# Path weights made between relus, second-convolution relus moved up, and the last 64 keys held twice

## The edit

Three things are changed. (1) ACT makes the rows of `path_w` of blocks 0 and 1 ahead, and those of blocks 2 and 3 between its relus of chunk 1, each block ahead of the first relu of the block before; the loads of the second chunk's staged rows are issued ahead of the bias rows. (2) In the second convolution the first relus of image pair 0 stand ahead of ACT's copies of setup weights, those of pair 1 behind them. (3) The 25 tiles of keys are now all of 128, and the last holds the last 64 keys twice; in it the low part of the values stands in the lower rows of `v_hi`, so that one matmul gives high x high and low x high, and `v_lo` holds the values again over zeros for high x low: four matmuls instead of six in the last `pv` of each stage. For this the last 64 keys are written twice (small extra copies of ACT and DVE once per image), the values' inputs are loaded twice, and POOL takes half of the low parts `xp_lo` of image 0.

```diff
+NMT = -(-PIX // PART)
+MT = [PART] * NMT
+LAST = NMT - 1
+TAIL = PIX - LAST * PART
+TWICE = slice(PIX, PIX + TAIL)
...
@@ sync
             load_staged(0, 0)
             load_x(0, 0)
+            load_staged(0, 1)
             sp.wait_ge(bias_ready, 1)
...
-            for b in range(1, SUMS):
+            for b in range(2, SUMS):
                 load_staged(0, b)
...
@@ gpsimd
-                pool.wait_ge(y1_act, 2 * min(j + 2, NCH) - 1 + u % 2)
+                pool.wait_ge(y1_act, 2 * u + 2 if j == 0 else 2 * min(j + 2, NCH) - 1 + u % 2)
...
+            for j in range(NCH):
+                i = j % XP_RING
+                pool.wait_ge(xp_hi_done, j + 1)
+                pool.tensor_tensor(xp_lo[i][:, 1], xp_f[:, j, 1], xp_hi[i][:, 1].bitcast(F32),
+                                   ALU.subtract).then_inc(xp_split_two, 1)
...
-                    m = MT[i]
+                    m = PART if i < LAST else TAIL
...
@@ scalar
-            for count, src, hi, _ in setup_parts:
-                act.wait_ge(setup_mm, count)
-                A(hi, src, ACT.Copy).then_inc(setup_hi, 1)
...
             for j in range(2):
-                for q in range(2):
-                    relu_one(j, q)
+                relu_one(j, 0)
+            for count, src, hi, _ in setup_parts:
+                act.wait_ge(setup_mm, count)
+                A(hi, src, ACT.Copy).then_inc(setup_hi, 1)
...
+            for j in range(2):
+                relu_one(j, 1)
...
-            for p in range(BPATHS):
-                path_row(1, p)
-            for g in range(1, BLOCKS):
-                for p in range(BPATHS):
+            def path_rows(g):
+
+                for p in range(BPATHS if g else 0):
                     path_row(0, g * BPATHS + p)
-                for p in range(HALF_BLOCK):
+                for p in range(HALF_BLOCK if g else BPATHS):
                     path_row(1, g * BPATHS + p)
+
+            for g in range(2):
+                path_rows(g)
...
                 for k, p in enumerate(BY_ACT):
+                    if isinstance(n, int) and n == FIRST_BY_ACT and p // BPATHS > BY_ACT[k - 1] // BPATHS and k:
+                        if p // BPATHS + 1 < BLOCKS:
+                            path_rows(p // BPATHS + 1)
                     act.wait_ge(z_act_done, n * N_ACT + k + 1)
...
             def v_high(b, i):
                 m = MT[i]
                 act.wait_ge(v_done, NMT * (b + 1) + i + 1)
+                if i == LAST:
+                    A(v_lo[0:TAIL, i], v_out(i)[0:TAIL], ACT.Copy).then_inc(v_twin_done, 1)
                 A(v_hi[0:m, i], v_out(i), ACT.Copy).then_inc(v_hi_done, 1)
...
@@ vector
-                dve.tensor_tensor(xp_lo[i][:, :, :], xp_f[:, j], xp_hi[i][:, :, :].bitcast(F32),
+                dve.tensor_tensor(xp_lo[i][:, 0], xp_f[:, j, 0], xp_hi[i][:, 0].bitcast(F32),
                                       ALU.subtract).then_inc(xp_split, 1)
...
-                m = MT[i]
+                rows = slice(0 if i < LAST else TAIL, PART)
                 dve.wait_ge(v_hi_done, NMT * (b + 1) + i + 1)
-                dve.tensor_tensor(v_lo[0:m, i], v_out(i), v_hi[0:m, i].bitcast(F32),
-                                  ALU.subtract).then_inc(v_lo_done, 1)
+                dve.tensor_tensor((v_lo if i < LAST else v_hi)[rows, i], v_out(i)[rows],
+                                  v_hi[rows, i].bitcast(F32), ALU.subtract).then_inc(v_lo_done, 1)
...
@@ tensor, pv
-                    ins = products(ps[:, BANK_O + k, 0:CHUNK],
-                                   [(v_hi[0:m, i, c], p_hi[0:m, r]),
-                                    (v_hi[0:m, i, c], p_lo[0:m, r]),
-                                    (v_lo[0:m, i, c], p_hi[0:m, r])],
-                                   first=i == 0, last=i == NMT - 1)
+                    pairs = [(v_hi[:, i, c], p_hi[:, r]), (v_hi[:, i, c], p_lo[:, r]),
+                             (v_lo[:, i, c], p_hi[:, r])]
+                    if i == LAST:
+                        pairs = [(v_hi[:, i, c], p_hi[:, r]), (v_lo[:, i, c], p_lo[:, r])]
+                    ins = products(ps[:, BANK_O + k, 0:CHUNK], pairs, first=i == 0, last=i == LAST)
```

More of the change, by code:

```diff
@@ L57 @@
 FIRST_STEADY = 4
+FIRST_BY_ACT = 1
 LEFT = [HALF_DVE + d // 2 for d in range(3, N_DVE, 2)]
 assert len(LEFT) == N_ACT
-MT = [PART] * 23 + [96, 96]
-NMT = len(MT)
-MOFF = [sum(MT[:i]) for i in range(NMT)]
+NMT = -(-PIX // PART)
+MT = [PART] * NMT
+MOFF = [i * PART for i in range(NMT)]
+LAST = NMT - 1
+TAIL = PIX - LAST * PART
+TWICE = slice(PIX, PIX + TAIL)
+assert 2 * TAIL == PART
 QSUB = CHUNK // 4
@@ L250, in conv_attention_kernel @@
     cursor[0] = l0_base
-    t_hi = place("t_hi", [PART, HALVES, PIX], F32R)
-    t_lo = place("t_lo", [PART, HALVES, PIX], F32R)
+    t_hi = place("t_hi", [PART, HALVES, PIX + TAIL], F32R)
+    t_lo = place("t_lo", [PART, HALVES, PIX + TAIL], F32R)
     v_hi = place("v_hi", [PART, NMT, CIN], F32R)
@@ L388, in conv_attention_kernel @@
     xp_split = sem("xp_split")
+    xp_split_two = sem("xp_split_two")
     proj_done = sem("proj_done")
@@ L402, in conv_attention_kernel @@
     t_lo_done = sem("t_lo_done")
+    v_twin_done = sem("v_twin_done")
+    v_zeroed = sem("v_zeroed")
+    tail_hi_done = sem("tail_hi_done")
+    tail_lo_done = sem("tail_lo_done")
     v_done = sem("v_done")
@@ L610, in load_values @@
                 for t, spill in ((xv_hi, hi_spill), (xv_lo, lo_spill)):
-                    sp.dma_start(t[q % 2][:, :, 0:w].bitcast(F32),
-                                 spill[:, :, b * PIX + at:b * PIX + at + w])\
-                      .then_inc(xv_loaded[q % 2], 16)
+                    if q == VGROUPS - 1:
+                        for side in range(0, PART, TAIL):
+                            sp.dma_start(t[q % 2][:, :, side:side + TAIL].bitcast(F32),
+                                         spill[:, :, b * PIX + at:b * PIX + at + TAIL])\
+                              .then_inc(xv_loaded[q % 2], 16)
+                    else:
+                        sp.dma_start(t[q % 2][:, :, 0:w].bitcast(F32),
+                                     spill[:, :, b * PIX + at:b * PIX + at + w])\
+                          .then_inc(xv_loaded[q % 2], 16)
             def load_next(n):
@@ L637, in _ @@
                 sp.wait_ge(xp_split, j + 1)
+                sp.wait_ge(xp_split_two, j + 1)
                 for t, spill in ((xp_hi, hi_spill), (xp_lo, lo_spill)):
@@ L943, in _ @@
                         .then_inc(proj_hi, 1)
+                    if j == NCH:
+                        A(t_hi[:, h, TWICE], ps[:, u % SRING, CHUNK - TAIL:CHUNK], ACT.Copy)\
+                            .then_inc(tail_hi_done, 1)
             def evac_out(g):
@@ L965, in t_high @@
                 A(t_dst(t_hi, u), ps[:, u % SRING, 0:CHUNK], ACT.Copy).then_inc(t_hi_done, 1)
+                if T_ORDER[u // 2] == NCH - 1:
+                    A(t_hi[:, u % 2, TWICE], ps[:, u % SRING, CHUNK - TAIL:CHUNK], ACT.Copy)\
+                        .then_inc(tail_hi_done, 1)
             def v_high(b, i):
@@ L1253, in _, with tail_low @@
             dve.sem_inc(bn4_ready, 1)
+            dve.wait_ge(xp_normed, 1)
+            dve.memset(v_lo[TAIL:PART, LAST].bitcast(F32), 0.0).then_inc(v_zeroed, 1)
+            def tail_low(h, u, b):
+                dve.wait_ge(tail_hi_done, HALVES * b + h + 1)
+                dve.tensor_tensor(t_lo[:, h, TWICE], ps[:, u % SRING, CHUNK - TAIL:CHUNK],
+                                  t_hi[:, h, TWICE].bitcast(F32), ALU.subtract)\
+                    .then_inc(tail_lo_done, 1)
             for j in range(NCH + 1):
@@ L1271, in _ @@
                     dve.wait_ge(proj_hi, u + 1)
+                    if j == NCH:
+                        tail_low(h, u, 0)
                     dve.tensor_tensor(t_lo[:, h, px], ps[:, u % SRING, 0:CHUNK],
@@ L1335, in t_low @@
                 dve.wait_ge(t_hi_done, T_UNITS * b + u + 1)
+                if T_ORDER[u // 2] == NCH - 1:
+                    tail_low(u % 2, u, b + 1)
                 dve.tensor_tensor(t_dst(t_lo, u), ps[:, u % SRING, 0:CHUNK],
@@ L1573, in _ @@
                 pe.wait_ge(xp_split, j + 1)
+                pe.wait_ge(xp_split_two, j + 1)
                 for h in range(HALVES):
@@ L1582, in _ @@
             pe.wait_ge(proj_lo, T_UNITS + USLACK)
+            pe.wait_ge(v_zeroed, 1)
             def query(t, slot, k):
@@ L1602, in qk @@
                               (t_lo[:, k, keys], xh)]
+                if i == LAST:
+                    pe.wait_ge(tail_lo_done, HALVES * (b + 1))
                 products(ps[0:MT[i], i % SRING, 0:CHUNK], pairs).then_inc(qk_done, 1)
@@ L1621, in v_of @@
                 if i % VGROUP == 0:
-                    count = (VGROUPS + 1 - q % 2) // 2
-                    pe.wait_ge(xv_loaded[q % 2], 2 * 16 * (count * (b + 1) + q // 2 + 1))
+                    last = VGROUPS - 1
+                    count = (VGROUPS + 1 - q % 2) // 2 + (q % 2 == last % 2)
```

(4 more changed lines are left out.)

## The computation

```python
# layer 0: x (4, 256, 56, 56) -> same shape; 32 paths of 4 channels each
y = einsum('bchw,kc->bkhw', x, w1) + b1;  y = relu(bn(y))      # 256 -> 128 channels
y = grouped_conv3x3(y, w2, groups=32) + b2; y = relu(bn(y))    # "second convolution"
y = einsum('bphxy,pch->bpcxy', y, w3) + b3                     # 4 -> 256 channels in each path
y = relu(bn_paths(y))                                          # own mean and variance per path, channel
x = bn(sum(y over the 32 paths) + x)
# layer 1: attention over the N = 3136 pixels of each image
q, k, v = Wq x, Wk x, Wv x
attn = softmax(q^T k)                                          # over the 3136 keys
return gamma * (v attn) + x
```

## The kernel as it stood

| | |
|---|---|
| median of 3 runs | 2898.14 us (2897.69 to 2903.34) |
| the profiled execution | 2897.07 us, span 2895.3 us |
| PE busy | 2707.1 us (94%) |
| DVE busy | 2260.6 us (78%) |
| ACT busy | 1700.8 us (59%) |
| POOL busy | 1585.8 us (55%) |
| chain of waits, by engine | PE 74%, issue 12%, DVE 9%, ACT 2% |
| 300 to 850 us (sum over paths) | DVE nearly always busy, clock 0.85 to 0.91 of full |
| 1000 to 1200 us (attention) | PE 199.95 of 200 us busy, clock 1.00 |

### Profiler output for the unedited kernel

The page is one execution under the profiler, slowest core; times in us unless marked ns, Lnnn a source line. Parts: engine busy times, 40 slices in busy tenths (PEclk is TensorE's granted clock), DMA queues, the critical chain, the costliest instruction groups (busy, mean ns, idle before and its releaser), DMA issues.

```text
span 2895.3 us, 45786 instructions
## 1 busy us (share of the span) xinstructions
PE 2707.1 (94%) x12574; PEld 2292.8 (79%) x12574; DVE 2260.6 (78%) x3348; ACT 1700.8 (59%) x3088; POOL 1585.8 (55%) x1084
## 2 busy tenths in 40 slices
PE   7985888888886999999999999999999999999997
PEld 3884555656655999888899889888899889999995
DVE  3766999999997687777768777867777885777777
ACT  5434455555555566666566666656666665666665
POOL 3548999999992144444424444533444451444545
PEclk9997988888887999999999999999999999999999
DMA  6002122222224311111421111242111123000100
GB/s 198 1 0 65 54 75 73 67 74 72 75 89 163 105 52 64 44 55 52 130 76 65 57 44 44 81 139 67 46 44 44 57 89 128 14 26 25 38 13 19
DMA packets 127221, 189.96 MB, mean 66 GB/s; under 512 B 23378, under 2 KB 116882, under 8 KB 127122
## 3 DMA queue, kind: packets, MB, share of 16 engines
q1 hardware_dynamic: 127122, 188.75, 20.6%
HBM read 117.99 MB, written 51.38 MB: 58 GB/s over the span
## 4 chain that ended last, share of the span: by engine, by line
PE 74%; issue 12%; DVE 9%; ACT 2%; DMA 1%; DVEq 1%; POOL 1%; SPq 0%; POOLq 0%; ACTq 0%
PE ps L1406 73%; DVE buf L1220 5%; DVE p_lo L1290 1%; DVE p_f L1357 1%; ACT path_w L884 1%; DMA xq_lo<-lo_spill 1%; DVEq L1209 0%; PE ps L1656 0%; PE ps L1497 0%; DMA lo_spill<-xp_lo 0%; POOL o_buf L785 0%; ACT xn L960 0%; ACT p_hi L983 0%; ACT dull L903 0%; DVE o_buf L1323 0%
## 5 line engine op out<-in xcount | busy, mean ns | idle before, releaser
L797 POOL TENSOR_TENSOR p_sum<-p_f,p_sum 128x448 f32<-128x448 f32 (+1 forms) x644 | 761.4, 1182 | 677.8 <-DVE p_lo L1290 675.5
L1406 PE MATMUL ps<-staged,path_w 98*128 98x448 f32 x1792 | 550.4, 449 | 109.4 <-DVE buf L1220 81.0
L1283 DVE TENSOR_TENSOR row_max<-ps,row_max 128x448 f32<-128x448 f32 (+1 forms) x644 | 399.2, 620 | 322.4 <-ACT scores L956 322.1
L1220 DVE SCALAR_TENSOR_TENSOR buf<-ps,buf 128x896 f32<-128x896 f32 x615 | 621.0, 1083 | 16.7 <-PE ps L1406 13.0
L983 ACT ACTIVATE p_hi<-p_f 128x448 fp32r<-128x448 f32 (+1 forms) x700 | 404.1, 577 | 334.4 <-PE ps L1406 329.5
L1406 PEld LDWEIGHTS ps<-staged,path_w 98*128 98x128 f32 x1792 | 371.5, 228 | 288.3 <-DVE buf L1220 229.6
L1290 DVE TENSOR_TENSOR p_lo<-p_f,p_hi 128x448 fp32r<-128x448 f32 (+1 forms) x700 | 541.8, 775 | 2.4 <-ACT p_hi L983 1.1
L1406 PE MATMUL ps<-p_hi,v_hi 128*128 128x448 f32 (+1 forms) x1400 | 523.8, 374 | 18.9 <-DVE p_lo L1290 18.0
L760 POOL TENSOR_TENSOR buf<-buf,buf 128x896 f32<-128x896 f32 x243 | 513.6, 2114 | 33.9 <-ACT buf L913 13.9
L1406 PE MATMUL ps<-xq_hi,t_hi 128*128 (+3 forms) x1400 | 528.2, 377 | 1.3 <-DVE t_lo L1272 1.3
L1406 PE MATMUL ps<-p_hi,v_lo 128*128 128x448 f32 (+1 forms) x1400 | 513.4, 367 | 0.0
(11 more groups left out here) (193 smaller groups left out, 2736.2 us busy)
## 6 DMA issues: line engine op xcount, KB each, us to landing
xq_hi<-hi_spill SPq DMA_DIRECT2D x43, 448.0 KB, 3.9
xq_lo<-lo_spill SPq DMA_DIRECT2D x43, 448.0 KB, 4.6
x_ring<-in_x SPq DMA_DIRECT2D x28, 448.0 KB, 8.2
staged<-y_hi SPq DMA_DIRECT2D x224, 56.0 KB, 1.9
x_again<-in_x SPq DMA_DIRECT2D x28, 448.0 KB, 3.4
s_spill<-buf SPq DMA_DIRECT2D x28, 448.0 KB, 3.2
x_res<-s_spill SPq DMA_DIRECT2D x28, 448.0 KB, 4.2
out<-o_buf SPq DMA_DIRECT2D x28, 448.0 KB, 2.9
```

The lines of the kernel that those rows point to most:

```text
L797: pool.tensor_tensor(p_sum[0:m, :], p_f[0:m, i % FRING], (p_f[0:m, 0] if i == 1 else p_sum[0:m, :]), ALU.add)\
L1220: dve.scalar_tensor_tensor(acc, ps[:, s:s + 2, 0:CHUNK], 0.0, acc if i or like else x_again[0][:, :, :], ALU.max, ALU.add).then_inc(dve_re ...
L1283: dve.tensor_tensor(row_max[0:m, :], ps[0:m, i % SRING, 0:CHUNK], scores[0:m, 0] if i == 1 else row_max[0:m, :], ALU.max)\
L1406: return nc.tensor.matmul(out, lhsT, rhs, start=start, stop=stop)
```

## Measured

Change in run time: -0.29%.

The changed kernel takes 2891.76 us (median of 20 runs, 2885.26 to 2895.47) beside 2899.81 us of the kernel before on the same chips. The ratio is 0.9971 (0.9965 to 0.9978), so the change saves about 8.4 us (6.4 to 10.1; 2898 us times one minus the ratio, as in all that follows).

A forecast was written before the change was run, and what follows sets the result against it. TensorE was taken as the bound in attention, with removed matmuls counting only up to the next wait. The terms 8.8 - 1 + 3 - 1 gave about 10 us saved: 2888 us, in a range of 2881 to 2895.

The forecast's parts named there:

- The wait that was to limit it: At a stage's end in attention, the spreading of the maxima waits for DVE's diag, with 0.1 us allowed for the signal.
- Only part of a removed matmul is gained: Attention stage ends: two matmuls, 0.41 us, go; spreading moves up 0.3 us; 24 x 0.3 plus 4 x 0.41, about 8.8 us.
- the end of the last image: One of 4 ends of an image in attention, each counted as gaining the full 0.41 us.
- The first stages of the images: Start of each image: extra values copy and last-tile split delay the first subtraction up to 0.4 us, about 1 us in all.
- the sum of the terms for them: Keys in attention: 8.8 us gained at the stage ends, less about 1 us at the images' first subtractions.
- The relus moved up: Second convolution, before ACT's first rounding: five copies and two relus fill 3.14 us of idle time; close to 3 us gained.
- The path weights: First sums: 10 us of rows leave the first relu's path, but POOL's sums and block 3's rows make 1 us lost.

## Review

### Why the prediction was right, and which of its steps was not

The prediction was 2888 us in a range of 2881 to 2895, faster; measured were 2891.76 us beside 2899.81 us of the kernel before, a gain of 8.4 us where about 10 were forecast. The direction and the source of the gain were right. The wait that was to limit it was the wrong one, and that the size still came out is in part luck.

**The main cause** of the gain is the two matmuls missing at the end of each of 28 stages of attention. With only these put back in the changed kernel the ratio to the kernel before went from 0.9971 to 1.0003, 9.3 us (some 6 to 12). Its stages are 0.24 us longer, and 28 of these make 6.7 us. That PE sets the pace there is seen in the profile: it was busy 199.95 of 200 us.

**Only part of a removed matmul is gained: right, but by another wait.** The step said that 0.41 us are taken out of a stage's end and 0.3 are left, since the spreading of the maxima then waits for DVE's `diag`, with 0.1 us for the signal. That wait is met in three of the 24 ends with a spreading: there PE starts 0.05 to 0.06 us behind `diag`, and 0.35 us are gained. In the other 21, `sum_up`, which stands ahead of the spreading, waits for POOL's last addition of exponentials and starts 0.05 us behind it; the spreading follows 0.81 us later, with `diag` done 0.12 to 0.18 us before. The prediction had no term for POOL there; its rows came from one of the three ends where POOL is early. From turning to spreading the median went from 2.39 to 2.16 us, so 0.23 us of the 0.41 are gained and not 0.3. With the two matmuls put back `sum_up` has 0.32 us to spare behind POOL's signal (median), so no more than that can be gained, and 0.09 us of it are lost again because the spreading comes 0.81 us and not 0.72 behind a `sum_up` that waited. At the end of the last image nothing is: PE had waited for POOL there before the change as well, and `sum_up` now starts 1.09 us behind the matmul before it instead of 0.69; 0.41 had been counted.

The stage as a whole lost 0.38 us (64.06 to 63.68), more than the step said. Of that 0.14 us stay when the two matmuls are put back and come with the equal tiles, which the prediction had counted at nothing; 0.10 of them lie in the last 36 matmuls before the turning, where two tiles had 96 keys. Why the matmuls start a few ns further apart there, those of full tiles too, isn't shown. So 0.3 was nearly right by two errors that cancel.

**The first stages of the images: the term was about right, its trace reads worse.** The step gave the extra copy and split of the last values up to 0.4 us at the first subtraction, about 1 us in all. Measured, that subtraction starts 1.34 us behind the spreading of the maxima instead of 0.95, 0.38 later. Where nothing else differs such a stage is 0.2 to 0.3 us longer: 64.03 us instead of 63.75 in the first image, and in the later ones 63.86 with the change in the keys beside 63.58 to 63.68 without. But the four stages took 63.76, 64.59, 64.60 and 63.65 us before and 64.03, 64.93, 65.59 and 64.93 us after, 2.9 us more. In three of the four after, and in two before, the matmuls lie wider apart (205 to 206 ns on average, not 201 to 203), which makes 1 us a stage, and in one PE also waited 1.1 us for a load of values where it otherwise waits about 0.5. With the keys alone changed the time fell by 5.8 us (3.2 to 8.4), where the sum of the terms for them was 7.8.

**The relus moved up: right.** The step said that two relus and five copies fill ACT's idle 3.14 us and close to 3 us are gained. The stretch before the first matmul fell by 2.49 us. Counted from the aggregation, ACT's rounding starts 2.77 us earlier, although ACT now stands still for 0.87 us before the first relu, waiting for its scale and bias, where the copies had filled that time; the other 0.28 us go behind it, where DVE's subtraction of the low part takes 2.50 us instead of 2.23. ACT is done with copies and relus at 67.80 and POOL's differences at 67.48, so ACT has become the last by 0.3 us. The step also took it that the gain is kept from there on. In the changed kernel it is, up to the second aggregation (124.3 us instead of 126.4); with the relus alone moved 1.2 us of it were lost behind, where the granted clock was at 0.50 for 5.9 us and not 3.1.

**The path weights are a small loss, not a gain of 10 us: right.** The step said that POOL's ten sums start and end where they did, that the fifth relu needs the first of them, and that block 3's rows then hold up the sixth relu by 5 us, for about 1 us. POOL's first sum stands 22.67 us behind the first path weight (22.65 before), the rows take 4.99 us behind the fifth relu, and DVE's additions are 1.0 to 1.3 us late. With block 3's rows moved ahead of the fifth relu DVE ran ahead and then waited 2.66 us for the last of POOL's ten sums, until 45.06 us behind the first path weight, as in the kernel before (45.11). In the time the loss is between nothing and some 6 us: 3.8 us (1.2 to 6.1) with the path weights alone changed in the kernel before, 1.4 us and unresolved when they are put back in the changed one.

**Left open.** The parts measured one by one (keys, relus, path weights) add up to 3.4 us of gain (5.8 + 1.4 - 3.8), the whole to 8.4. The intervals of the four, taken together, are about as wide as that gap of 5 us, so that interplay and noise can't be told apart.

The price of a removed matmul can also be estimated from the Trainium skill, "TensorE: Matmul & The Clock Gate", section "Back-to-back issue gap": its isolated gap of N / 2.4 + 2.5 ns gives 189 ns for 448 columns, an estimate. The traces here have 0.20 to 0.21 us between the starts of fp32r matmuls with a new weight load each, at a granted clock of 1.00, and the measurement decides. By the page's number 56 matmuls would be 10.6 us, by the traces 11.5 us.

### What to carry to other kernels

At the end of a pipelined stage a removed matmul is worth only what the next wait leaves. List every wait behind it, not only the last one, with the slack of each: here `sum_up` had 0.32 us to spare behind POOL's last addition and the spreading 0.34 us behind `diag`, so that neither could be left out, and one stage's rows don't speak for all. A distance from the end of an instruction to the start of the one behind it isn't the signal's time unless nothing else held the second back; where that was so it was 0.05 us here, and the 0.19 us beside `diag` in the stage shown is no wait for it. Work taken from in front of a stage is worth nothing when another engine, here POOL with ten sums in a row, starts and ends as before; look for the engine that is busy without a gap across the place. And when a gain is three thousandths, one profile's span says nothing: compare stretches between fixed events, and medians of like stages.

### What the runs showed of the hardware

**Time from a signal to the matmul.** A matmul that waits for POOL's addition starts 0.05 us behind its end (21 ends of a stage in the changed kernel), one that waits for DVE's `diag` 0.05 to 0.06 us behind it (three ends).

**Two lengths of like stages.** Like stages of attention come in two lengths, with no difference in their waits that would explain it. In the changed kernel 17 of the 20 like stages lie at 63.25 to 63.83 us and three at 64.37 to 64.43. These windows are two neighbouring stages of it, each from one reduction of the maxima to the next (window; us, busy of PE, PEld, DVE, ACT and POOL, clock, DMA share, GB/s):

```profile
1536.70:1600.30 63.60, 63.58 (x316) 57.73 (x315) 50.00 (x84) 41.95 (x81) 30.33 (x26) 1.00 0.16 52
...
1600.30:1664.70 64.40, 64.37 (x315) 57.63 (x314) 49.74 (x83) 42.00 (x81) 30.46 (x26) 1.00 0.15 50
```

PE is busy throughout in both and the granted clock is 1.00. From about the 125th matmul of the stage on, the starts lie 0.207 us apart (median) in the long one and 0.202 us in the short one, which adds up to 0.8 us. What switches it isn't shown. With the keys alone changed the long form fell on eight of 20 stages, with block 3 earlier on one, and seven such stages at 0.7 us each, an estimate from these lengths, move a profile by some 5 us. Among the first stages of the images 9 of 16 are long in the four kernels with four matmuls in the last `pv` and 2 of 16 in the four with six; whether that is the change's doing is open too.

**The clock in the first convolution.** In four of eight traces the granted clock was at its lower level for 6.8 us there, and the 48 matmuls took 21.2 us instead of 18.3 (19.3 in one trace with a second wait for x). PE had stood idle for 2.95 to 3.35 us before those matmuls in the four; in two of the others it stood idle for 3.13 and 3.86 us and the clock stayed at 1.00, so the idle time alone doesn't decide it.
